# Turning by TensorE in the first tiles, weights loaded in 14 pieces, and a new order of VectorE and of the transfers

**Profiler page.** One profiled execution on the slowest core, in us unless ns is written; L12 is line 12 of the kernel. 1 busy time (PEld: TensorE's weight loads), 2 busy tenths in 40 slices (PEclk: granted clock), 3 DMA queues, 4 the chain that ended last, 5 costly groups with the idle time before them and its releaser, 6 DMA issues.

```text
span 2062.9 us, 60543 instructions
## 1 busy us (share of the span) xinstructions
PE 1871.4 (91%) x25752; PEld 1488.1 (72%) x25752; DVE 1175.4 (57%) x2618; ACT 544.1 (26%) x1230; POOL 642.3 (31%) x776
## 2 busy tenths in 40 slices
PE   5556999999999999999999999999999999999897
PEld 4335777777777777777777777777777777777676
DVE  4354655665565566556556655655665565566543
ACT  2012222322222222222222222222322222232222
POOL 1012333333333333333332333333333333333233
PEclk9667999999999999999999999999999999999999
DMA  8583455545445554444455444455545445554310
GB/s 253 182 281 97 124 150 147 156 127 148 142 126 150 147 159 132 141 138 137 141 147 158 134 138 139 125 151 148 157 127 145 142 129 148 145 150 122 109 57 22
DMA packets 306800, 292.48 MB, mean 142 GB/s; under 512 B 42977, under 2 KB 255073, under 8 KB 306529
## 3 DMA queue, kind: packets, MB, share of 16 engines
q1 hardware_dynamic: 305248, 288.07, 47.3%
q10 hardware_dynamic: 1280, 0.53, 0.1%
HBM read 155.27 MB, written 141.82 MB: 144 GB/s over the span
## 4 chain that ended last, share of the span: by engine, by line
PE 63%; DMA 15%; DVE 11%; SPq 4%; issue 3%; ACT 3%; ACTq 0%; POOL 0%; DVEq 0%; POOLq 0%
PE gu_acc L755 26%; PE work L736 21%; PE down_acc L767 9%; DMA landed<-zT_scr 8%; DMA zT_scr<-turned 4%; PE scan_acc L725 3%; PE scan_acc L708 3%; SPq L336 2%; DVE turned L896 2%; DVE state L964 2%; DVE x_tok L891 2%; ACT hid L586 2%; DVE hid L969 2%; DMA z_scr<-v_rows 1%; DVE k_sin L946 1%
## 5 line engine op out<-in xcount | busy, mean ns | idle before, releaser
L520 POOL TENSOR_TENSOR hid_lo<-hid,hid_hi 128x256 fp32r<-128x256 f32 x352 | 262.0, 744 | 795.9 <-ACT hid_hi L596 795.8
L755 PE MATMUL gu_acc<-x_hi,gw 128*128 128x256 f32 x1372 | 377.6, 308 | 7.2 <-DVE hid L969 2.0
L586 ACT ACTIVATE hid<-gu_acc,gate_scale 128x256 f32<-128x256 f32 x343 | 162.6, 474 | 769.2 <-PE gu_acc L755 767.8
L755 PE MATMUL gu_acc<-x_hi,uw 128*128 128x256 f32 x1372 | 344.5, 283 | 0.0
L755 PE MATMUL gu_acc<-x_lo,uw 128*128 128x256 f32 x1372 | 343.1, 281 | 0.0
L755 PE MATMUL gu_acc<-x_lo,gw 128*128 128x256 f32 x1372 | 342.6, 281 | 0.0
L964 DVE SCALAR_TENSOR_TENSOR state<-scan_acc,half_step,state 128x256 f32<-128x256 f32 x512 | 223.1, 477 | 199.3 <-PE scan_acc L725 195.5
L969 DVE SCALAR_TENSOR_TENSOR hid<-gu_acc,up_scale,hid 128x256 f32<-128x256 f32 x343 | 165.5, 483 | 290.3 <-ACT hid L586 290.3
L755 PEld LDWEIGHTS gu_acc<-x_hi,gw 128*128 128x128 f32 x1372 | 257.5, 188 | 43.3 <-DVE hid L969 17.0
L767 PE MATMUL down_acc<-dw,hid_hi 128*128 128x512 f32 x704 | 282.3, 401 | 2.2 <-POOL hid_lo L520 2.1
L767 PE MATMUL down_acc<-dw,hid_lo 128*128 128x512 f32 x704 | 278.8, 396 | 0.0
(11 more groups left out here) (88 smaller groups left out, 2133.9 us busy)
## 6 DMA issues: line engine op xcount, KB each, us to landing
x_fm<-xT SPq DMA_DIRECT2D x64, 256.0 KB, 3.4
k_scr<-k_tok SPq DMA_DIRECT2D x32, 512.0 KB, 6.2
kT_scr<-turned SPq DMA_DIRECT2D x128, 128.0 KB, 2.9
kT<-kT_scr SPq DMA_DIRECT2D x32, 512.0 KB, 3.4
k_rows<-k_scr SPq DMA_DIRECT2D x512, 32.0 KB, 2.0
z_scr<-v_rows SPq DMA_DIRECT2D x32, 512.0 KB, 3.1
z_tok<-z_scr SPq DMA_DIRECT2D x512, 32.0 KB, 1.8
x_tok<-x SPq DMA_DIRECT2D x32, 512.0 KB, 3.9
```

The source lines that it names most:

```text
L520: pool.tensor_tensor(hid_lo[m % RING][:], hid[m % 2][:], hid_hi[m % RING][:].bitcast(F32), ALU.subtract).then_inc(hid_lo_ready, 1)
L586: act.activation(hid[m % 2][:], gu_bank(n, m)[:, 0:TOK], ACT.Silu, scale=gate_scale[:, m:m + 1]).then_inc(silu_done, 1)
L755: mm = pe.matmul(gu_bank(n, m)[:, k * TOK:(k + 1) * TOK], lhsT=w[:, c, m * P:(m + 1) * P].bitcast(dt), rhs=part[:, c].bitcast(dt), start=( ...
```

**Starting point.**

| what | value |
|---|---|
| time, median of 3 runs (lowest, highest) | 2067.89 us (2067.1, 2076.71) |
| profiled execution: own time, span | 2065.14 us, 2062.9 us |
| PE / PEld / DVE / ACT / POOL busy share of the span | 91% / 72% / 57% / 26% / 31% |
| median issue to landing: kT load, x_tok load | 3.4 us, 3.9 us |
| 1000 to 1057 us: PE busy, granted clock, DMA share, GB/s | 54.22 us, 1.00, 0.48, 140 |
| 80 to 100 us: PE busy, granted clock, DMA share, GB/s | 3.99 us, 0.69, 0.49, 144 |
| 100 to 120 us: the same | 9.97 us, 0.67, 0.67, 233 |
| 140 to 160 us: the same | 6.64 us, 0.67, 1.01, 296 |
| first feed-forward matmul of TensorE | at 174.58 us |
| one tick in the middle (state step of slot 9 to the next) | 998.64 to 1058.80 us, 60.16 us |
| VectorE's two normalizations of y at 1025.52 us | 1.09 us |

**Task.**

```python
k = rotary(x @ Wk.T); v = x @ Wv.T             # 16 heads of 32
def step(W, kv):                               # 256 steps of 16 tokens
    kc, vc = kv
    z = kc @ W                                 # per batch and head
    grad = kc.T @ ((z - vc) * inv_n)
    return (W - LR * grad, z)
_, zs = lax.scan(step, W0, (k_c, v_c))
out = layernorm(zs) * ln_gamma + ln_beta
x1 = layernorm(x + out @ Wo.T)
g, u = (x1 @ gate_w.T) * gate_s, (x1 @ up_w.T) * up_s       # 1408 wide, ternary weights
y = layernorm(x1 + ((silu(g) * u) @ down_w.T) * down_s)
```

**Patch.**

- K of tiles 0 to 2, and z and x1 of tile 0, are turned by TensorE into PSUM; ScalarE copies the turned K to `kT`. The stores and loads of these are gone.
- Weights are copied and loaded in smaller pieces, in other places of SyncE's order; the V rows of tile 1 are loaded by ScalarE's queue; the load of x_fm in tick 1 goes behind the z transfers.
- In every tick SyncE issues the load of turned z right behind its store, and the x load behind that; the second half of the V rows and the first store of V go ahead of the output store.
- In every tick VectorE turns both halves of z before the scaling of slot 2, rotates K at the end of slot 12 rather than in slot 13, and normalizes y behind the scaling and the statistics of z in slot 0.
- `half_step`, the mask of the scan's step, lies behind `rstd` in SBUF.

```diff
+COPIES, LOADS = (2, 2, 3), (NC, 2, 3)
+ROW_TILES = 2
...
-        half_step = sb("half_step", [P, 2])
...
+        half_step = sb("half_step", [P, 2])
...
+        def k_by_dma(n):
+            return n >= EARLY_TICKS
+        def z_by_dma(n):
+            return n not in (0, LAST)
...
             def tick(t):
                 sc, o, y = t - 1, t - 2, t - 4
                 if within(sc) and sc >= 1:
                     load_k_half1(sc)
+                if within(sc) and sc >= ROW_TILES:
+                    load_v_half1(sc)
+                if within(t):
+                    store_v(t, 0)
                 if within(y):
                     sp.wait_ge(y_ready, 2 * y + 2)
                     sp.dma_start(out[:, rows(y), :].rearrange("b t f -> t b f"), y_tok[:]).then_inc(out_stored, 16)
-                if within(sc) and sc >= 1:
-                    load_v_half1(sc)
-                if t == 2:
-                    load_ffn(0, 0)
-                    load_ffn(0, 1)
-                if within(t):
-                    store_v(t, 0)
-                if within(o) and o != LAST:
+                if within(o) and z_by_dma(o):
                     store_znT(o)
+                    load_znT(o)
                 if within(o):
                     load_x(o)
-                if within(o) and o != LAST:
-                    load_znT(o)
                 if t == 2:
-                    load_ffn(1, 0)
+                    for c in range(NC):
+                        load_ffn(0, c, c + 1)
...
+            def copy_kT(n, b):
+                act.wait_ge(k_turned, 2 * n + b + 1)
+                if n >= 1:
+                    act.wait_ge(k_cols_ready, 4 * n)
+                act.activation(kT[:, :, b * NC:(b + 1) * NC, :].rearrange("p a c t -> p c a t"),
+                               k_turn_bank(n, b).rearrange("p (c a t) -> p c a t", c=NC, t=HEAD), ACT.Copy
+                               ).then_inc(kT_in, 8)
...
+            def turn(dst, src, b, done):
                 for c in range(NC):
+                    mm = pe.transpose(dst[:, c * P:(c + 1) * P], src[:, b, c * P:(c + 1) * P], eye[:])
                 mm.then_inc(done, 1)
...
+                    if t == 0 and s == 3 or t in (1, 2) and s == 6:
+                        turn_k(t)
+                    if o == 0 and s == 4 or o == LAST and s == 5:
+                        turn_zn(o)
+                    if within(o) and not z_by_dma(o) and s == 10:
+                        turn_x1(o)
...
@@ VectorE
-                    if within(yn) and s == 0:
-                        normalize(2, yn, 0, y_tok, y_tok, y_ready)
-                        normalize(2, yn, 1, y_tok, y_tok, y_ready)
-                    if within(o) and o != LAST and s == 2:
+                    if within(o) and z_by_dma(o) and s == 2:
                         turn_zn(o, 0)
+                        turn_zn(o, 1)
...
-                    if within(t + 1) and s == 13:
-                        rotate(t + 1, 0)
...
                         stats_of(0, 1, z_tok)
                         moments_of(0, o)
+                    if within(yn) and s == 0:
+                        normalize(2, yn, 0, y_tok, y_tok, y_ready)
+                        normalize(2, yn, 1, y_tok, y_tok, y_ready)
...
-                    if within(o) and o != LAST and s == 2:
-                        turn_zn(o, 1)
...
+                    if within(t + 1) and s == 12:
+                        rotate(t + 1, 0)
```

More of the change, by code:

```diff
@@ L48 @@
 EARLY_TICKS = 3
+COPIES, LOADS = (2, 2, 3), (NC, 2, 3)
 HALF_UNITS = {1: (0, 2), 2: (2, NC)}
+ROW_TILES = 2
+LAST = NT - 1
 ZEROED = 3
@@ L229, in v_bank, with kT_before, zT_before, k_turn_bank @@
             return (gu_acc, down_acc[1])[b] if n == 0 else work
-        LAST = NT - 1
+        def k_by_dma(n):
+            return n >= EARLY_TICKS
+        def kT_before(n):
+            return max(0, n - EARLY_TICKS)
+        def z_by_dma(n):
+            return n not in (0, LAST)
+        def zT_before(n):
+            return max(0, min(n, LAST) - 1)
+        def k_turn_bank(n, b):
+            return scan_acc[:, b, :] if n == 0 else (gu_acc, down_acc[1])[b][:]
+        def z_turn_bank(n, b):
+            return scan_acc[:, b, :] if n == LAST else (gu_acc, down_acc[1])[b][:]
         def by_token(buf, b):
@@ L238, in gu_bank, with turned_z @@
             return scan_acc[:, 2, :] if m % 2 and (n == LAST or n == LAST - 1 and m >= 3) else gu_acc[:]
[L240 to L248, removed]
+        def turned_z(n, b):
+            if z_by_dma(n):
+                return by_token(landed, b)
+            return z_turn_bank(n, b).rearrange("p (c a t) -> p c a t", c=NC, t=HEAD)
         def token_blocks(fm_buf, b):
@@ L340, in store_kT @@
                 sp.wait_ge(k_turned, 2 * n + 2)
-                if n >= 1:
-                    sp.wait_ge(kT_in, 16 * n)
+                sp.wait_ge(kT_in, 16 * n)
                 store_turned(kT_scr, kT_stored)
             def load_kT(n):
-                sp.wait_ge(kT_stored, 64 * (n + 1))
-                if n >= 1:
-                    sp.wait_ge(k_cols_ready, 4 * n)
+                sp.wait_ge(kT_stored, 64 * kT_before(n + 1))
+                sp.wait_ge(k_cols_ready, 4 * n)
                 sp.dma_start(kT[:].rearrange("p a g t -> p (a g t)"),
@@ L353, in store_znT @@
                 sp.wait_ge(zn_turned, 2 * n + 2)
-                if n >= 1:
-                    sp.wait_ge(znT_in, 16 * n)
+                if n >= 2:
+                    sp.wait_ge(znT_in, 16 * zT_before(n))
                 store_turned(zT_scr, znT_stored)
             def load_znT(n):
-                sp.wait_ge(znT_stored, 64 * (n + 1))
-                if n >= 1:
-                    sp.wait_ge(x1_lo_ready, 2 * n)
+                sp.wait_ge(znT_stored, 64 * zT_before(n + 1))
+                sp.wait_ge(x1_lo_ready, 2 * n)
                 sp.dma_start(landed[:].rearrange("p a g t -> p (a g t)"),
@@ L366, in store_x1T @@
                 sp.wait_ge(x1_turned, 2 * n + 2)
-                if n >= 1:
-                    sp.wait_ge(x1T_in, 16 * n)
+                if n >= 2:
+                    sp.wait_ge(x1T_in, 16 * zT_before(n))
                 store_turned(x1T_scr, x1T_stored)
             def load_x1T(n):
-                sp.wait_ge(x1T_stored, 64 * (n + 1))
+                sp.wait_ge(x1T_stored, 64 * zT_before(n + 1))
                 sp.wait_ge(zn_low, 2 * n + 2)
@@ L399, in _, with copy_ffn, load_ffn @@
             sp.wait_ge(zeroed, ZEROED)
-            def copy_ffn(i, half):
+            def copy_ffn(i, c0, c1):
                 dst, src = ((gw_scr, gwT), (uw_scr, uwT), (dw_scr, dwT))[i]
[L403 to L407, removed]
+                sp.dma_start(dst[c0 * P:c1 * P].rearrange("(c p) n -> p c n", p=P),
+                             src[c0 * P:c1 * P].rearrange("(c p) n -> p c n", p=P)).then_inc(ffn_copied[i], 16)
+            def load_ffn(i, c0, c1):
                 dst, src = ((gw, gw_scr), (uw, uw_scr), (dw, dw_scr))[i]
-                c = slice(*((0, NC // 2), (NC // 2, NC), (0, 6), (6, NM))[half if i < 2 else half + 2])
-                sp.wait_ge(ffn_copied[i], 32)
-                sp.dma_start(dst[:].bitcast(F32)[:, c], src.rearrange("(c p) n -> p c n", p=P)[:, c]
+                sp.wait_ge(ffn_copied[i], 16 * COPIES[i])
+                sp.dma_start(dst[:, c0:c1].bitcast(F32), src[c0 * P:c1 * P].rearrange("(c p) n -> p c n", p=P)
                              ).then_inc(ffn_in[i], 16)
@@ L439, in tick @@
                 if t == 0:
-                    store_kT(t)
-                    load_kT(t)
                     load_k_half0(t)
@@ L444, in tick @@
                 if t == 1:
-                    copy_ffn(2, 0)
+                    copy_ffn(1, 2, NC)
                 if t == 2:
-                    load_ffn(1, 1)
+                    load_ffn(1, 0, 2)
                 if within(sc):
                     store_z(sc, 0, NS // 2)
-                if within(t) and t >= 1:
+                if within(t) and k_by_dma(t):
                     store_kT(t)
+                if t == 1:
+                    copy_ffn(2, 0, 4)
+                if t == 2:
+                    load_ffn(1, 2, NC)
                 if within(sc):
                     load_z(sc, 0, NS // 2, 16)
-                if within(t) and t >= 1:
+                if within(t) and k_by_dma(t):
                     load_kT(t)
                 if t == 2:
-                    load_ffn(2, 0)
+                    load_ffn(2, 0, 4)
                 if within(t) and t >= 1:
                     load_k_half0(t)
-                if within(o) and o != LAST:
+                if within(o) and z_by_dma(o):
                     store_x1T(o)
                 if t == 2:
-                    load_ffn(2, 1)
-                if within(t) and t >= 1:
+                    load_ffn(2, 4, 8)
+                if within(t) and t >= ROW_TILES:
                     load_v_half0(t, 0)
-                if within(o) and o != LAST:
+                if within(o) and z_by_dma(o):
```

(115 more changed lines are left out.)

6 lines of the change are left out of this document (1 added, 5 removed).

**Forecast.** The prediction took TensorE to bound the kernel from about 175 us on, and transfers and what VectorE waits for to bound the start. It summed 2068 - 40 (busy stretch) - 23 (start) = 2005 us, range 1970 to 2042.

**Outcome.** Run time went down by 5.2%.

| | before | changed kernel |
|---|---|---|
| time, median (lowest, highest) | 2068.91 us of 4 runs (2067.1, 2076.71) | 1962.53 us of 4 runs (1960.48, 1962.59) |
| ratio, 95% interval | | 0.9477 [0.9451, 0.9502] |
| span of the profiled execution | 2062.9 us | 1960.7 us |
| first feed-forward matmul starts at | 174.58 us | 148.59 us |
| from there to the end of the span | 1888.3 us | 1812.1 us |

The kernel is 106 us faster, and the changed one also varies less. Of the 102.2 us between the two spans, 26.0 us lie before the first feed-forward matmul and 76.2 us behind it. The last row of the table takes the distance between successive starts of VectorE's scaling of the down projection, which runs once per tick; the first start is at 235.5 us before and at 207.6 us after.

The account below looks back on a forecast made before the run.

Parts of the forecast that it names:

- the two waits that it named: TensorE's waits in some 29 ticks, for K's rotation and the low part of turned z: 37.2 us each, 1.3 per tick.
- the term for the stretch in which TensorE is busy: From about 175 us on: net 1.8 us times 29 ticks would save 52 us, counted as 40.
- the discount: In the TensorE-bound stretch, some of the 52 us will surface as a next wait, so 40 are counted.
- The start: First 175 us, bound by transfers and what VectorE waits for: 23 of 37 us counted as saved.
- The rotation: Each tick: moved ahead of a state step of 0.9 us, so about 0.9 of TensorE's 1.3 us wait goes.
- The z round trip: Each tick: z load first and halves turned together land turned z 2 to 3 us sooner, exceeding TensorE's 1.3 us wait.
- its three waits: Idle times in the first 175 us: 14.56, 10.46 and 11.94 us; the 10.46 us z round-trip wait goes entirely.
- The price of y's new place: Each tick: y normalizations (1.09 us) between z's statistics and the first state step cost 0.4 us.
- The rival: State step pushed back 1.09 us per tick becomes the limit, start stays late: 2095 us; slower by over 0.5%: 0.04.

Follow-up runs that it names:

- the four moves alone: Kernel before with rotation at the end of slot 12, both z halves turned together, z load ahead of x load, half_step behind rstd: 1971.51 us, ratio 0.9483.

**Why the prediction was right or wrong.**

The prediction was 2005 us, faster, in a range of 1970 to 2042 us; measured were 1962.5 us. The direction and the two waits that it named were right, the sum was too small, and the step that failed is the term for the stretch in which TensorE is busy: 52 us by its sum, cut to 40, measured 76.2 us. Per tick it reckoned 1.3 us for the wait for z and 0.9 for that for the rotation of K, less 0.4 for y, and took off 0.4 for waits that would surface elsewhere: 1.4 us. Measured were 2.74 us. Of them 2.2 are waits (1.33 for the rotation, 1.1 for z, less 0.2 for a new wait for the scan's state step), 0.3 are gate/up matmuls that got shorter with the moved mask, and 0.2 other matmuls, those behind the vanished waits above all. So three things were mis-sized: the rotation's term (0.9 for 1.33), the matmuls, which stood at nothing (0.5), and the discount (0.4 for none).

The main cause of the outcome: in each of some 29 ticks TensorE stood waiting twice, for VectorE's rotation of K and for the low part of turned z, 37.2 us each from 180 to 1980 us, and both waits came from the order in which VectorE and SyncE did their work: reordering it alone took them away. In the changed kernel they are 0.3 and 3.4 us. The kernel before with only these orders changed (rotation one place earlier, both halves of z turned together, the z load ahead of the x load) and the 8-byte mask moved took 1971.5 us where the kernel before took 2079.8 us on the same chip, a ratio of 0.9483 against 0.9477 of the whole change. The mask alone, on the same chip, took 2073.3 us.

- The start. Predicted 23 us, from the round trip of z that TensorE's turning removes and from 5 MB less to move (measured: 5.2 MB less). The first feed-forward matmul came 26.0 us sooner in the two profiles, but the point moves from run to run. In two kernels with the old start, on another chip, it came at 172.2 and 172.3 us, and in three with the whole new start at 152.7 to 152.9 us (156.9 us with the rotation put back): 19.5 us sooner. So 23 us is about right, and its three waits all shrank (14.56 to 7.04, 10.46 to 2.11, 11.94 to 2.13 us). But the turning by TensorE, the smaller weight pieces and the other order of transfers were never run apart, so that the reasons given for the 23 us are not shown.
- The rotation. Predicted 0.9 of the 1.3 us wait, since it passes one state step of 0.9 us. With the rotation alone put back the tick grew by 1.41 us, and the time from the first feed-forward matmul on by 37.3 us. The step passed was not only the state step but also its own wait for TensorE's scan matmuls (0.89 us in the kernel before), so the whole wait went, and with it 0.27 us behind it: nine matmuls ended 2.37 us behind the wait, and without it 2.10 us behind the matmul before them. Too small by 0.5 us per tick.
- The z round trip. Predicted that turned z lands 2 to 3 us sooner, so that the 1.3 us wait goes. It landed 2.7 us sooner behind z's normalization (median 10.7 for 13.4 us), and from 300 to 1800 us 3.4 of 29.6 us of the wait were left. Right. With the x load ahead again and z turned in two parts the tick grew by 1.84 us, more than that, since TensorE then waited 1.67 us per tick, where it had waited 1.2 in the kernel before, and since the clock was low more often. Why the wait is the longer one there is not shown. For the measured outcome the clock did not matter: from the first feed-forward matmul on TensorE worked 10.1 us at the lower level in the kernel before and 12.6 us in the changed one. In the kernel before one wait of 3.04 us ended at 1227.69 us, and the windows there show the clock at 0.50 for 3 us and twelve matmuls in 4.55 instead of 3.07 us. The Trainium skill, page "TensorE: Matmul & The Clock Gate", section "HAM oscillation — how this bites in real kernels", describes waits for transfers between matmuls that bring the throttle back; this case's traces agree in kind, with 0.52 and 0.50 granted after 2.79 us of wait, but behind another wait of 2.58 us in the same run 1.00 stayed granted.
- The price of y's new place, behind the statistics of z. Predicted 0.4 us per tick; with y normalized in its old place the tick was 0.24 us shorter and TensorE's wait for the state step was gone from the middle of the kernel. Right in kind, somewhat too dear.
- The mask. It was in the diff and not in the sum. With it alone the kernel took 2073.3 against 2079.8 us, without it alone the changed kernel 1968.8 us, on another chip than its 1962.5 us. The gate/up matmuls are 0.3 us per tick shorter with it, and some 6 us of the time are its likely share, not shown beyond the noise of the runs.
- The discount. 12 of 52 us were taken off for waits that would surface elsewhere. With the four moves alone TensorE's waits listed in 1500 us were under 3 us together: nothing surfaced. VectorE was busy only 57% of the span before and 60% after.
- The rival. A state step pushed back by 1.09 us per tick that becomes the next limit, with a start as late as before, 2095 us (29 times 1.09 us on top of 2068 us make 2100, not 2095): the push is there, but cost 0.24 us per tick, since TensorE came to the scan only a little earlier than the step was done (its wait: 5.3 us in 26 ticks).

The single effects (1.41, 1.84 and 0.17 us, less 0.24) make 3.18 us per tick, the measured fall is 2.74 us. Each was taken with the others already in place, so they need not add up; the wait for z, which was longer with the others in place than in the kernel before, is one part of the 0.4 us.

**What to carry to other kernels.**

When one engine is 95% busy in a steady loop and its few waits recur once per iteration, look at what the producing engine or queue did just before: an independent piece of work in front of the awaited one costs its own length and its own waits. Price a removed wait a little above its listed time: here the matmuls behind a wait of 1.33 us took 0.27 us more. Moves in the loop and work in the start should be timed apart: here four small moves in the loop came within 9 us of the whole change, and one move that came with it cost some 8 us unseen. And look at the granted clock before small differences between two profiles are explained: here it made up to 15 us between two of them, by estimate.

**What the runs showed of the hardware.**

- Waits of TensorE of 2.12 (changed kernel, at 812.6 us), 2.79 and 3.04 us were each followed by 3 us at a granted clock of 0.50 or 0.51, with twelve matmuls in 4.57, 5.49 and 4.55 us instead of 3.07. Behind others the clock stayed at 1.00 and the twelve took 3.06 or 3.07 us: 2.12 us (at 266.9 us) and 2.21 us (at 1590.4 us) in the kernel before, 2.58 us (at 544.1 us) with the x load ahead and z turned in two parts. In that kernel a wait of 1.73 us (at 720.4 us) had a window of 0.61 behind it. So the length of the wait alone did not decide it. Behind the 25 waits of 1.33 us, with the rotation put back, the clock stayed at 1.00.
- With its waits gone, the kernel's times also lie closer together: 1970.98 to 1974.62 us in 4 runs of the four moves, 2066.87 to 2084.42 us in 17 of the kernel before on the same chip. It is not a rule: the changed kernel with the mask back ran from 1962.64 to 1971.32 us. In the kernel before the 26 ticks take 59.22 to 63.42 us, with the four moves 56.30 to 58.19 us, and in the kernel where only the rotation binds, 27 of 28 ticks lie between 58.84 and 59.07 us.
- Moving eight bytes in SBUF, so that `x1_hi` and `x1_lo` start 8 bytes lower, made a 256-column matmul that reads them 279 instead of 281 ns in the mean, 0.028 us less in a unit of 16. This held in the kernel before and in the changed one; other operands moved along, so that it is these two tiles' address is argued, not shown.
